# Single-pass fp32 scores, a later turn of the queries and the mean on ScalarE in a decoder layer's first attention

### Which function is being tuned?

```python
q = (hidden_states @ Wq.T).reshape(B, L, H, D)        # H = 32 heads, D = 128
k = (hidden_states @ Wk.T).reshape(B, L, KVH, D)      # KVH = 8
v = (hidden_states @ Wv.T).reshape(B, L, KVH, D)
q = _apply_rope(q, cos, sin)
k = _apply_rope(k, cos, sin)
dt = jax.nn.softplus(hidden_states @ Win.T + dt_bias)
...
scores = jnp.einsum('bhnid,bhnjd->bhnij', qc, kc)
decay = jnp.where(causal, jnp.exp(G[..., :, None] - G[..., None, :]), 0.0)
y_intra = jnp.einsum('bhnij,bhnjd->bhnid', scores * decay, xc)
...
rms = jnp.sqrt(jnp.mean(jnp.square(y), axis=-1, keepdims=True) + RMS_EPS)
y = y / rms * gnorm_w
gate = (hidden_states @ Wg.T).reshape(B, L, H, D)
y = y * (gate * jax.nn.sigmoid(gate))
return y.reshape(B, L, H * D) @ Wo.T
```

### Which lines change?

The scores of the first attention become one plain fp32 matmul of unsplit operands, so the high and low parts of turned keys and queries, with the VectorE subtractions that made them, go. ScalarE still copies the turned tiles out of PSUM. The queries are turned between the two halves of the third chunk instead of ahead of the decay logs, and ScalarE copies them after the decay exponentials and the gate's tanh. The mean of squares moves from GpSimd to ScalarE. VectorE applies the gate right behind the older z's low part, ahead of the whole second chunk instead of between its halves.

```diff
...
             act.wait_ge(pe_chunk, chunk_done("v", t))
             act.activation(v_tok[:, HPG * t:HPG * (t + 1), :], heads(bank("v", t)), ACT.Copy).then_inc(act_v, 1)
 
-        def high_k_turned(t):
+        def store_k_turned(t):
             act.wait_ge(pe_tk, t + 1)
-            act.activation(k_high[:, HPG * t:HPG * (t + 1), :], heads(ps_turn[:, :]), ACT.Copy).then_inc(act_tk, 1)
-
-        def high_q_turned(g):
+            act.activation(k_t[:, HPG * t:HPG * (t + 1), :], heads(ps_turn[:, :]), ACT.Copy).then_inc(act_tk, 1)
+
+        def store_q_turned(g):
             act.wait_ge(pe_tq, g + 1)
             if g >= 1:
                 act.wait_ge(pe_score, g)
-            act.activation(q_high[:, :], ps_turn[:, :], ACT.Copy).then_inc(act_tq, 1)
+            act.activation(q_t[:, :], ps_turn[:, :], ACT.Copy).then_inc(act_tq, 1)
 
         def gate_tanh(g):
 
...
 
             act.wait_ge(pe_y, g + 1)
             if g >= 1:
-                act.wait_ge(pool_mean, g)
+                act.wait_ge(pool_rms, g)
             for h in range(HPG):
                 cols = slice(h * P, (h + 1) * P)
-                squared = act.activation(square[:, cols], ps_y[:, cols], ACT.Square, accum_out=ssq[:, 0, h:h + 1])
+                squared = act.activation(square[:, cols], ps_y[:, cols], ACT.Square, accum_out=ssq[:, h:h + 1])
             squared.then_inc(act_square, 1)
+            act.wait_ge(act_square, g + 1)
+            act.activation(mean_square[:, :], ssq[:, :], ACT.Identity, bias=eps[:, :], scale=1.0 / P).then_inc(act_mean, 1)
 
         def high_z(g):
             act.wait_ge(pe_tz, g + 1)
...
                 act.activation(ln_dt[:, :], ln_dt[:, :], ACT.Ln).then_inc(act_dt, 1)
             if g in (0, 2):
                 store_v(g // 2)
-                high_k_turned(g // 2)
+                store_k_turned(g // 2)
             if g >= 1:
                 high_due(position)
             if g >= 2:
...
             if g >= 1:
                 square_y(g - 1)
             high_due(position + 1)
-            high_q_turned(g)
             if g >= 1:
                 exp_decay(g)
             gate_tanh(g)
+            store_q_turned(g)
             high_due(position + 2)
             if g == 0:
                 exp_decay(0)
...
                                            signed[:, s, :].unsqueeze(1).broadcast_to([P, HPG, P // 2]), ALU.mult)
             turned.then_inc(dve_rope, 1)
 
-        def low_k_turned(t):
-            dve.wait_ge(act_tk, t + 1)
-            groups = slice(HPG * t, HPG * (t + 1))
-            dve.tensor_tensor(k_low[:, groups, :], heads(ps_turn[:, :]), k_high[:, groups, :].bitcast(F32),
-                              ALU.subtract).then_inc(dve_tk, 1)
-
-        def low_q_turned(g):
-            dve.wait_ge(act_tq, g + 1)
-            dve.tensor_tensor(q_low[:, :], ps_turn[:, :], q_high[:, :].bitcast(F32), ALU.subtract).then_inc(dve_tq, 1)
-
         def apply_decay(g):
             dve.wait_ge(act_decay, g + 1)
             dve.wait_ge(pe_score, g + 1)
...
         for g in range(NG):
             if g >= 1:
                 apply_decay(g - 1)
-            if g == 2:
-                low_k_turned(1)
             low_due(position)
             rope("q", g)
             if g == 0:
-                low_k_turned(0)
                 cumulate()
             if g == 1:
                 rope("k", 1)
             if g >= 2:
                 low_z(g - 2)
-            low_due(position + 1, 0)
             if g >= 1:
                 apply_gate(g - 1)
-            low_due(position + 1, 1)
+            low_due(position + 1)
             if g == 0:
                 dve.wait_ge(pe_pieces, 1)
                 dve.tensor_copy(cum3[:, :], ps_y[0:3 * NH, 0:P]).then_inc(cum_ready, 1)
-            low_q_turned(g)
             low_due(position + 2, 0)
             make_gate(g)
             low_due(position + 2, 1)
...
         apply_decay(NG - 1)
         low_due(position)
         low_z(NG - 2)
-        low_due(position + 1, 0)
         apply_gate(NG - 1)
-        low_due(position + 1, 1)
+        low_due(position + 1)
         low_due(position + 2)
         low_z(NG - 1)
         low_due(position + 3)
...
 
         def normalise_z(g):
 
-            sums, mean_square, inverse_rms = (ssq[:, i, :] for i in range(3))
-            pool.wait_ge(act_square, g + 1)
-            if g == 0:
-                pool.wait_ge(pool_const, 3)
-            pool.tensor_scalar(mean_square, sums, 1.0 / P, EPS, ALU.mult, ALU.add).then_inc(pool_mean, 1)
-            pool.wait_ge(pool_mean, g + 1)
-            if g >= 1:
-                pool.wait_ge(pool_z, g)
-            pool.tensor_tensor(inverse_rms, mean_square, minus_half[:, :], ALU.pow).then_inc(pool_rstd, 1)
-            pool.wait_ge(pool_rstd, g + 1)
+            pool.wait_ge(act_mean, g + 1)
+            pool.wait_ge(*((pool_z, g) if g else (pool_const, 3)))
+            pool.tensor_tensor(inverse_rms[:, :], mean_square[:, :], minus_half[:, :], ALU.pow).then_inc(pool_rms, 1)
+            pool.wait_ge(pool_rms, g + 1)
             pool.wait_ge(dve_z, g + 1)
-            pool.tensor_tensor(heads(z[:, :]), heads(z[:, :]), per_head(inverse_rms), ALU.mult).then_inc(pool_z, 1)
+            pool.tensor_tensor(heads(z[:, :]), heads(z[:, :]), per_head(inverse_rms[:, :]), ALU.mult).then_inc(pool_z, 1)
 
         def add_bar(g):
 
...
 
         def turn_k(t):
             pe.wait_ge(pool_rope, rotated("k", t))
-            pe.wait_ge(*((dve_tq, 2) if t else (dve_xt, HALVES)))
+            pe.wait_ge(*((act_tq, 2) if t else (dve_xt, HALVES)))
             turn(ps_turn, summands["k"][0]).then_inc(pe_tk, 1)
 
         def turn_q(g):
             pe.wait_ge(pool_rope, rotated("q", g))
 
-            pe.wait_ge(*{0: (dve_tk, 1), 1: (dve_tq, 1)}.get(g, (dve_zt, g - 1)))
+            pe.wait_ge(*{0: (act_tk, 1), 1: (act_tq, 1)}.get(g, (dve_zt, g - 1)))
             turn(ps_turn, tok_q).then_inc(pe_tq, 1)
 
         def decay_logs(g):
...
 
         def scores(g):
 
-            pe.wait_ge(dve_tq, g + 1)
-            pe.wait_ge(dve_tk, g // HPG + 1)
+            pe.wait_ge(act_tq, g + 1)
+            pe.wait_ge(act_tk, g // HPG + 1)
             if g >= 1:
                 pe.wait_ge(dve_prob, g)
             else:
                 pe.wait_ge(dve_dt, 3)
-            keys, queries = (k_high[:, g, :], k_low[:, g, :]), (q_high[:, :], q_low[:, :])
-            product3(pe, ps_score[:, :], keys, queries, True, True).then_inc(pe_score, 1)
+            pe.matmul(ps_score[:, :], k_t[:, g, :], q_t[:, :], start=True, stop=True).then_inc(pe_score, 1)
 
         def mix_values(g):
             pe.wait_ge(dve_prob, g + 1)
...
 
         def turn_z(g):
             pe.wait_ge(pool_z, g + 1)
-            pe.wait_ge(*{0: (dve_tk, 2), NG - 1: (act_xtk, 1)}.get(g, (dve_tq, g + 2)))
+            pe.wait_ge(*{0: (act_tk, 2), NG - 1: (act_xtk, 1)}.get(g, (act_tq, g + 2)))
             turn(ps_turn, z).then_inc(pe_tz, 1)
 
         def turn_keys(after):
...
             if g >= 2:
                 turn_z(g - 2)
             project("gate", g)
-            turn_q(g)
             if g == 0:
                 pe.wait_ge(dve_dt, 1)
                 pe.transpose(ps_y[:, 0:P], pieces[:, :], ident[:, :]).then_inc(pe_pieces, 1)
             else:
                 decay_logs(g)
-            if g < 2:
-                project(*THIRD[g])
-                if g == 1:
-                    turn_k(1)
-            else:
-                project_out(*THIRD[g])
+            (project if g < 2 else project_out)(*THIRD[g], amid={KH: lambda: turn_q(g)})
+            if g == 1:
+                turn_k(1)
             if g == 0:
                 decay_logs(0)
             scores(g)
...
```

More of the change, by code:

```diff
@@ L162, in build @@
     zeros = sb("zeros", [P, WIDE], BF16)
-    k_high, k_low = sb("k_high", [P, NG, P], F32R), sb("k_low", [P, NG, P], F32R)
-    q_high, q_low = sb("q_high", [P, WIDE], F32R), sb("q_low", [P, WIDE], F32R)
+    k_t = sb("k_t", [P, NG, P])
     v_tok = sb("v_tok", [P, NG, P])
@@ L168, in build @@
     q_t, gate, decay, prob, square, z = (sb(s, [P, WIDE]) for s in ("q_t", "gate", "decay", "prob", "square", "z"))
-    ssq, minus_half = sb("ssq", [P, 3, HPG]), sb("minus_half", [P, HPG])
+    ssq, mean_square, inverse_rms, minus_half = (sb(s, [P, HPG]) for s in ("ssq", "mean_square", "inverse_rms", "minus_half"))
     xk_t, xv_tok = sb("xk_t", [P, KV_RING, WIDE]), sb("xv_tok", [P, KV_RING, WIDE])
@@ L204, in build @@
     pool_const, dve_softplus = sem("pool_const"), sem("dve_softplus")
-    dve_rope, pool_rope, pe_tk, act_tk, dve_tk, pe_tq, act_tq, dve_tq, act_v = (
-        sem(s) for s in ("dve_rope", "pool_rope", "pe_tk", "act_tk", "dve_tk", "pe_tq", "act_tq", "dve_tq", "act_v"))
+    dve_rope, pool_rope, pe_tk, act_tk, pe_tq, act_tq, act_v = (
+        sem(s) for s in ("dve_rope", "pool_rope", "pe_tk", "act_tk", "pe_tq", "act_tq", "act_v"))
     act_tanh, dve_gate, pe_decay, act_decay, pe_score, dve_prob, pe_y = (
```

(4 more changed lines are left out.)

### What did one profiled run look like?

How to read it: one execution, slowest core, us unless ns; L and a number is a source line. 1 busy time by engine, 2 the same in 40 slices (tenths; PEclk the granted TensorE clock), 3 DMA queues, 4 the chain that set the end, 5 groups by cost and what they waited for, 6 DMA issues and landing times.

```text
span 303.8 us, 4298 instructions; the slowest of 8 cores (300.3 to 303.8 us)
## 1 busy us (share of the span) xinstructions
PE 279.4 (92%) x1419; PEld 224.4 (74%) x1419; DVE 278.2 (92%) x433; ACT 238.0 (78%) x439; POOL 58.2 (19%) x52
## 2 busy tenths in 40 slices
PE   6749789899899999999898999999999999699996
PEld 2538567687687787887686888888888867488885
DVE  2498999999999999998998989999999989999993
ACT  3387988879669787995989998987978775787940
POOL 1051035506326145042002101101101000000000
PEclk9797999999999999999999999999999999799999
DMA  6999999777858868799779999998998972979801
GB/s 151 289 353 338 321 323 311 259 247 289 278 198 257 274 263 276 235 277 331 292 250 297 337 316 341 370 337 299 313 292 275 284 270 58 362 229 287 325 0 35
DMA packets 13414, 82.31 MB, mean 271 GB/s; under 512 B 1744, under 2 KB 2256, under 8 KB 3920
## 3 DMA queue, kind: packets, MB, share of 16 engines
q1 hardware_dynamic: 13392, 82.04, 82.2%
HBM read 81.77 MB, written 0.26 MB: 270 GB/s over the span
## 4 chain that ended last, share of the span: by engine, by line
PE 45%; issue 16%; DVE 16%; POOL 11%; DMA 6%; ACT 5%; SPq 1%; POOLq 0%; ACTq 0%; DVEq 0%
DVE w_low L587 9%; PE ps_proj L117 8%; PE ps_proj L119 8%; PE ps_proj L118 8%; DMA raw<-in_v 4%; PE ps_out L117 4%; PE ps_out L119 4%; PE ps_out L118 4%; POOL tok_q L960 3%; POOL z L975 3%; PE ps_turn L1094 3%; ACT w_high L312 2%; POOL ssq L968 2%; DMA raw<-in_xq 2%; PE ps_y L1206 2%
## 5 line engine op out<-in xcount | busy, mean ns | idle before, releaser
L587 DVE TENSOR_TENSOR w_low<-raw,w_high 128x1024 fp32r<-128x1024 f32 x150 | 191.4, 1313 | 6.6 <-ACT w_high L312 6.5
L312 ACT ACTIVATE w_high<-raw 128x1024 fp32r<-128x1024 f32 x150 | 150.2, 1069 | 11.3 <-DMA raw<-in_k 3.5
L117 PE MATMUL ps_proj<-w_high,xt_high 128*128 128x512 f32 x152 | 64.0, 421 | 8.1 <-DVE w_low L587 5.1
L119 PE MATMUL ps_proj<-w_high,xt_low 128*128 128x512 f32 x152 | 61.3, 403 | 0.0
L118 PE MATMUL ps_proj<-w_low,xt_high 128*128 128x512 f32 x152 | 61.2, 402 | 0.0
L117 PEld LDWEIGHTS ps_proj<-w_high,xt_high 128*128 128x128 f32 x152 | 29.6, 195 | 17.0 <-DVE w_low L587 9.1
L119 PEld LDWEIGHTS ps_proj<-w_high,xt_low 128*128 128x128 f32 x152 | 29.6, 195 | 6.7
L118 PEld LDWEIGHTS ps_proj<-w_low,xt_high 128*128 128x128 f32 x152 | 29.7, 196 | 5.5
L117 PE MATMUL ps_out<-w_high,left_high 128*128 128x512 f32 x76 | 31.6, 416 | 0.0
L119 PE MATMUL ps_out<-w_high,left_low 128*128 128x512 f32 x76 | 30.1, 396 | 0.0
L118 PE MATMUL ps_out<-w_low,left_high 128*128 128x512 f32 x76 | 30.0, 395 | 0.0
(11 more groups left out here) (211 smaller groups left out, 439.8 us busy)
## 6 DMA issues: line engine op xcount, KB each, us to landing
raw<-in_gu SPq DMA_DIRECT2D x10, 1024.0 KB, 6.1
raw<-in_q SPq DMA_DIRECT2D x8, 1024.0 KB, 7.6
raw<-in_gate SPq DMA_DIRECT2D x8, 1024.0 KB, 7.3
raw<-in_o SPq DMA_DIRECT2D x8, 1024.0 KB, 5.1
raw<-in_xk SPq DMA_DIRECT2D x8, 1024.0 KB, 8.5
raw<-in_xv SPq DMA_DIRECT2D x8, 1024.0 KB, 7.2
raw<-in_xq SPq DMA_DIRECT2D x8, 1024.0 KB, 8.1
raw<-in_xo SPq DMA_DIRECT2D x8, 1024.0 KB, 7.1
```

The costliest lines, as they stand in the source:

```text
L117: pe.matmul(out, lh, rh, start=first, stop=False)
L119: return pe.matmul(out, ll, rh, start=False, stop=last)
L312: act.activation(w_high[:, c % SPLIT, half(h), :], raw[:, c % RAW, half(h), :], ACT.Copy).then_inc(act_high, 1)
L587: dve.tensor_tensor(w_low[:, c % SPLIT, half(h), :], raw[:, c % RAW, half(h), :], w_high[:, c % SPLIT, half(h), :].bitcast(F32), ALU.subtr ...
```

### How long did it take before?

| | |
|---|---|
| median of 3 runs | 306.37 us (305.74 to 307.84) |
| profiled execution | 305.77 us, span 303.8 us on core 4 (other cores 300.3 to 303.8) |
| PE busy | 279.4 us, 92% |
| DVE busy | 278.2 us, 92% |
| ACT busy | 238.0 us, 78% |
| POOL busy | 58.2 us, 19% |
| DMA | 82.31 MB, mean 271 GB/s |
| granted TensorE clock, by core | 0.983 to 1.000 |

### What did the forecast say?

VectorE was taken to pace the first attention's groups, with TensorE's room capping the gain: 8 x 0.44 = 3.5 us, less 0.5 us in the first groups, so 306.4 - 3.0 = 303.4 us, range 301.0 to 305.8.

### Did it help?

Change in run time: -1.4%.

The changed kernel takes 302.23 us (median of 4 runs, 301.81 to 302.40), against 306.37 us before (median of 3, 305.74 to 307.84); the ratio is 0.9857 with a 95% interval of 0.9825 to 0.9889.

A forecast was written before the change was run, and what follows sets the result against it.

The forecast's parts named there:

- VectorE never rests, so a group lasts as long as its work; the subtraction of 0.68 us goes: First attention: VectorE, busy 10.00 of 10.00 us, sets a group's 12.3 us; the change takes 0.68 us from each of 8.
- TensorE stops the gain at 0.44 us a group: First attention: TensorE's 0.64 us idle per group, less 0.2 us added work, caps the gain at 0.44 us, 3.5 us in all.
- The plain product at 0.9 us against 0.70: Scores on TensorE: one plain fp32 product, estimated at 0.9 us, replaces three taking 0.70 us, 0.2 us more per group.
- Turning the queries later hides the 0.54 us wait: First attention: turning queries half a chunk later hides TensorE's 0.54 us wait for the rotated queries.
- The later stages start that much earlier: After the first attention: stages are unchanged and start earlier by the time gained, 3.0 us in the sum.
- The mean's move is worth nothing alone: GpSimd loses the 1.13 us mean; its chain has slack, z being turned a group later, so alone this gains nothing.
- The first groups give 0.5 us less, for their DMA share of 0.9 and more: First groups of the first attention: at a DMA share of 0.9 and more, they give some 0.5 us less gain.
- ScalarE, which now waits for the later queries, delivers the high parts late: Slower case, chance 0.08: ScalarE delivers weights' high parts late, losing 0.5 us in each of 8 groups, about 310 us.

### Why was the prediction right in its time and wrong in its cause?

The change took the kernel from 306.37 to 302.23 us, 1.4%. Its main cause is the new place on VectorE of the gate, its multiply of the mixed values by the gate's. The move puts an operation that reads PSUM beside GpSimd's 1.29 us add of the rotated queries, where a low part (VectorE's subtraction of a weight half's rounded values from the raw ones, both operands in SBUF) had stood still for 0.65 us of its 1.87 us in each group of heads. With that one step moved and all else as before, groups fell from 12.03 to 11.44 us, and the stretch, from VectorE's first multiply of scores by decays to its eighth, from 86.15 to 82.77 us; the whole change reaches 82.20 us. In device time the step alone gave 0.7%, and all the rest without it 0.4%.

The kernels side by side, in one of the last groups, in us; "stood still" is the group less VectorE's own work, and the lengthened low parts add up to it within 0.02 us:

| kernel | VectorE's own work | stood still | group |
|---|---|---|---|
| before | 11.13 | 0.90 | 12.03 |
| before, plain scores alone | 10.53 | 1.50 | 12.03 |
| before, the gate's step moved alone | 11.13 | 0.31 | 11.44 |
| the change | 10.53 | 0.91 | 11.44 |
| the change, a subtraction put back | 11.13 | 0.31 | 11.44 |
| the change, the gate's step put back | 10.53 | 1.50 | 12.03 |
| before, GpSimd's add cut to 4 columns | 11.13 | 0.24 | 11.37 |

The group's time follows the gate's place, whether the subtraction is there or not.

- *The time and the direction.* 303.4 us was forecast, 302.23 us measured, inside the range of 301.0 to 305.8 us, and faster. That the sum came so close is in part luck: it gave the gain to the wrong operation. It came near because it capped the gain by TensorE's room, which holds whatever frees VectorE.
- *"VectorE never rests, so a group lasts as long as its work; the subtraction of 0.68 us goes."* This is the step that failed. VectorE was on the path, but its 10.00 busy us held 0.90 us a group of waiting for GpSimd. With the plain scores alone the last groups stayed at 12.03 us, and with a subtraction put back into the changed kernel they stayed at 11.44 us and the kernel at 302.46 us. In a steady group that operation is free, because it lies beside GpSimd's scaling of z; when it goes, a low part takes its place and waits. The mean length of a low part, 1.33 us, and single ones of 1.21 and 1.87 us could be seen beforehand in the trace of the kernel before.
- *The gate's move.* The prediction gave it no term at all, and it carries 3.38 of the stretch's 3.95 us.
- *"TensorE stops the gain at 0.44 us a group."* Mis-sized: a steady group lost 0.59 us. The 0.64 us of idle time was scaled up from a window; a steady group of the kernel before has one wait, of 0.52 us. But idle time between modelled matmul ends understates the slack, since each of these matmuls is recorded 0.40 us long and the next starts 0.23 us behind it: with GpSimd's add cut to 4 columns, and TensorE's work as before, the value mixes started 11.37 us apart, 0.66 us less than 12.03. Perfetto Trace Analysis in the Trainium skill, section "Identifying the Most-Contended Engine", says that matmul busy time is a poor gauge of how near TensorE is to its limit, because matmuls are pipelined; these traces agree, with 0.52 us of idle time against 0.66 us of slack. That TensorE comes next was right: with a quarter of some low parts left out, 3.3 us less for VectorE, the stretch lost only 1.5 us, and TensorE's mixes of the values started 11.45 us apart: that is its own work in a group, and it allowed 12.03 - 11.45 = 0.58 us where 0.44 was forecast. The last groups of the changed kernel, at 11.44 us, have nothing left to win from VectorE.
- *The plain product at 0.9 us against 0.70.* Right: the chain of work that ended last in the changed kernel has it at 0.86 us.

```profile
106.58 0.86 PE ps_score L1123 x2
```

- *"Turning the queries later hides the 0.54 us wait."* It did, and with the gate's old place TensorE then waited 0.2 to 0.9 us for the decayed scores instead: hidden on an engine that does not pace the group, it gives nothing. The turn was never tried by itself in the changed kernel, so what it allows there is open.
- *The later stages start that much earlier.* Nearly: between the stretch and the attention's residual add 0.2 to 0.4 us were lost again (16.26 to 16.29 us before, 16.46 to 16.70 us after).
- *The mean's move is worth nothing alone.* Right for the stretch: with the gate moved, the stretch is 82.77 us both with the mean on GpSimd and with it on ScalarE. The reason given, slack in GpSimd's chain, is argued and not shown. Most of the 1.13 us was itself waiting: where the mean began ahead of a low part and not beside it, it took 0.19 us.
- *The first groups give 0.5 us less, for their DMA share of 0.9 and more.* Partly right: the first of the seven distances grew (12.53 to 12.70 us), but the second gave 1.17 us, and the first three together gave 1.59 us, 0.2 us less than three times 0.59. The DMA share is not shown to be the reason: with the plain scores alone the first distance fell by 0.84 us. Of the second's 1.17 us, 0.59 come with the gate's move alone. The other 0.58 us is about the length of the keys' subtraction (0.60 us), which lay in that group; that it is this one is read from the traces and was not isolated.
- *"ScalarE, which now waits for the later queries, delivers the high parts late."* It happened once, in the first group, and in none of the later ones. On every core of the changed kernel ScalarE waited there for the turned queries, and VectorE stood idle for 0.2 to 1.7 us until the next high part came; the same wait shows in each run with the late turn and in none with the early one. Core 3 of the changed kernel:

```profile
33.82 0.60 ACT L357 ACTIVATE q_t<-ps_turn 128x512 f32<-128x512 f32 x1 [2.57 <-PE ps_turn L1073]
35.40 1.22 DVE L588 TENSOR_TENSOR w_low<-raw,w_high 128x1024 fp32r<-128x1024 f32 x1 [1.70 <-ACT w_high L311]
```

It lies ahead of the stretch, whose first multiply starts at 35.4 to 38.7 us before and at 36.3 to 38.5 us after; what it costs is lost in that spread.

With the gate's step alone moved, the device time fell by some 2.2 us where the stretch fell by 3.4. Part of the difference lies right behind the stretch, where VectorE now comes to the last but one z ahead of ScalarE. First core 4 of the kernel before, then of the kernel with this step moved:

```profile
127.92 0.75 DVE L691 SCALAR_TENSOR_TENSOR left_low<-ps_turn,half_gnorm,left_high 128x512 fp32r<-128x512 f32 x1 [0.16 <-ACT left_high L393]
```

```profile
124.03 0.75 DVE L691 SCALAR_TENSOR_TENSOR left_low<-ps_turn,half_gnorm,left_high 128x512 fp32r<-128x512 f32 x1 [0.76 <-ACT left_high L393]
```

From the first multiply to the attention's residual add it is 102.4 us before, 99.8 us on most cores with the step moved alone, 2.6 us less, and 98.7 to 98.9 us in the changed kernel, 3.6 us less. Open is the rest: what follows that residual add lasts 162.2 to 163.9 us before, 161.6 to 165.0 us with the step alone and 161.7 to 162.7 us in the changed kernel, and what drives that spread was not tried.

### What carries over to other kernels?

A row that shows an engine at 100% says nothing of waits inside its instructions: compare the lengths of equal instructions first, and look at what ran on GpSimd beside the long ones. Where VectorE and GpSimd work together, put VectorE operations with an operand in PSUM beside GpSimd's wide SBUF operations and those with two SBUF operands elsewhere; here that reordering of one step was worth 0.59 us in each steady group, as long as TensorE had that much room. An operation that fills such a wait is free, so taking it away gives nothing until the wait is gone.

### What did the runs show of the hardware?

- A VectorE subtraction with both inputs in SBUF (128x1024 fp32) took 1.21 us alone, 1.87 us beside a 1.29 us GpSimd add of 128x512 and 1.46 us beside a GpSimd multiplication of that size; cut to 4 columns, the add no longer lengthened it. Operations of 512 columns with one input in PSUM took 0.68 us beside either. SBUF — State Buffer in the Trainium skill, section "Who interferes with whom", states this as a rule: a VectorE instruction with two SBUF inputs contends with a GpSimd instruction that reads SBUF, and one with at most one SBUF input, outside the 2-port modes, does not; the order of issue decides which of the two stands still. The traces agree: the low part that began 0.50 us behind the add ended 1.08 us behind the add's end.
- GpSimd stands still too. Its power of 128x4 took 1.02 us in the kernel before and 2.00 us in the changed one, where it starts beside back-to-back low parts and ends 1.02 us behind the end of the first of them. Its mean of 128x4 took 1.17 us beside a low part and 0.19 us where it began ahead of one, and its scaling of z took 1.08 us in one kernel and up to 1.89 us in another.
- A plain fp32 product of 128x512 took 0.86 us of TensorE's time at a granted clock of 1.00, three single-pass fp32r ones 0.70 us.
